# Layer 1: the last convolution in other tile pairs and three bank pairs, filter steps and taps two by two

## The edit

The last convolution takes its tiles in the order 0 to 10, 15, 11 to 14, so its units are (0,1) to (8,9), (10,15), (11,12), (13,14). Units 0 to 4 go to banks 0 and 1, units 5, 6 and 7 to banks 2, 4 and 0; conv0's five units at the head go round three bank pairs. Units follow one another with no free step, from step 30 (32 before). Two filter steps are issued and then two taps.

```diff
-    GAP = TAPS + 1
-    LASTS = 32
+    CONVF = list(range(NT - 5)) + [NT - 1] + list(range(NT - 5, NT - 1))
+    LASTS = 30
...
-            return GAP * (u - ALONE // 2) + TAPS - 1
+            return TAPS * (u - ALONE // 2) + TAPS - 1
...
-            return LASTS + GAP * u + TAPS - 1
+            return LASTS + TAPS * u + TAPS - 1
...
-            return 2 * (u % 2) if u < ALONE // 2 else 0
+            return (2, 4, 0)[u % 3] if u < ALONE // 2 else 0
+
+        def convf_bank(u):
+
+            return (0, 0, 0, 0, 0, 2, 4, 0)[u]
...
-                    if u >= 2:
-
-                        gate(pe, conv0_ev, 2 * u - 2 if u < ALONE // 2 else 2 * u, passed)
+                    if u >= 3:
+
+                        gate(pe, conv0_ev, 2 * u - 4 if u <= ALONE // 2 else 2 * u, passed)
...
             def last_tap(u, t):
                 if t == 0:
-                    if u:
+                    if u == 5:
+                        gate(pe, prod_ready, STEPS, passed)
+                    elif u == 7:
+                        gate(pe, out_ready, 10, passed)
+                    elif 0 < u < 5:
                         gate(pe, out_ready, 2 * u, passed)
-                    else:
+                    elif u == 0:
                         gate(pe, conv0_ev, NT, passed)
                         gate(pe, f_halo, 1, passed)
                         gate(pe, weights_loaded[2], 32, passed)
-                    gate(pe, high_ready, min(u + 3, NP), passed)
-                quadrants(0, WF, t, 2 * u, 2 * u + 1, convf_done)
+                    gate(pe, high_ready, (3, 4, 5, 6, 7, 7, NP, NP)[u], passed)
+                quadrants(convf_bank(u), WF, t, CONVF[2 * u], CONVF[2 * u + 1], convf_done)
 
             def beside(s):
 
-                if s < LASTS:
-                    u, t = ALONE // 2 + s // GAP, s % GAP
-                    if u < NP and t < TAPS:
-                        conv0_tap(u, t)
-                elif (s - LASTS) % GAP < TAPS:
-                    last_tap((s - LASTS) // GAP, (s - LASTS) % GAP)
+                if s < (NP - ALONE // 2) * TAPS:
+                    conv0_tap(ALONE // 2 + s // TAPS, s % TAPS)
+                elif s >= LASTS:
+                    last_tap((s - LASTS) // TAPS, (s - LASTS) % TAPS)
...
-            for s in range(STEPS):
+            def filter_tap(s):
                 p, t = s // TAPS, s % TAPS
...
+                if s == 1:
+                    gate(pe, conv0_ev, ALONE, passed)
...
                 mm.then_inc(fil_done, 1)
+
+            for s in range(0, STEPS, 2):
+                filter_tap(s)
+                filter_tap(s + 1)
                 beside(s)
-            for s in range(STEPS, LASTS + GAP * NP):
+                beside(s + 1)
+            for s in range(STEPS, LASTS + TAPS * NP):
                 beside(s)
...
             def mix(c):
                 dve.wait_ge(convf_done, 4 * (c // 2) + 4)
...
+                ps, n = bank(convf_bank(c // 2) + c % 2), CONVF[c]
```

More of the change, by code:

```diff
@@ L913, in square @@
                     act.wait_ge(tile_squares, c)
-                a(SQ, tile(T, c), ACT.Square, bias=st[:, TT, 11:12], accum_out=sqt[:, c:c + 1]).then_inc(tile_squares, 1)
+                a(SQ, tile(T, CONVF[c]), ACT.Square, bias=st[:, TT, 11:12], accum_out=sqt[:, c:c + 1]).then_inc(tile_squares, 1)
             deviation(XX)
@@ L1161, in mix @@
                 dve.wait_ge(convf_done, 4 * (c // 2) + 4)
-                if c % QT == 0:
-                    dve.wait_ge(scaled, (c // QT + 1) % NQ + 1)
+                if c == 0:
+                    dve.wait_ge(scaled, NQ)
+                ps, n = bank(convf_bank(c // 2) + c % 2), CONVF[c]
                 if c % 2 == 0:
-                    ins = v.scalar_tensor_tensor(tile(T, c), tile(X, c), 1.0, bank(0), ALU.mult, ALU.add, accum_out=ts[:, c:c + 1])
+                    ins = v.scalar_tensor_tensor(tile(T, n), tile(X, n), 1.0, ps, ALU.mult, ALU.add, accum_out=ts[:, n:n + 1])
                 else:
-                    for src, dst, n, _, _ in crossed(c):
-                        ins = v.scalar_tensor_tensor(tile(T, n)[dst], tile(X, n)[dst], 1.0, bank(1)[src], ALU.mult, ALU.add,
+                    for src, dst, n, _, _ in crossed(n):
+                        ins = v.scalar_tensor_tensor(tile(T, n)[dst], tile(X, n)[dst], 1.0, ps[src], ALU.mult, ALU.add,
                                                      accum_out=ts[dst, n:n + 1])
@@ L1178, in blocks @@
                 dve.wait_ge(out_ready, c + 1)
-                v.tensor_reduce(BS[:, c, :], tile(T, c).rearrange("p r (q w) -> p q r w", w=4), mybir.AxisListType.XY, ALU.add
+                v.tensor_reduce(BS[:, CONVF[c], :], tile(T, CONVF[c]).rearrange("p r (q w) -> p q r w", w=4), mybir.AxisListType.XY, ALU.add
                                 ).then_inc(blocks_ready, 1)
```

## The program it belongs to

```python
def _L1_conv_ref(x, w0, b0, w1, b1, w2, b2, w3, b3, wf, bf):
    ...
    pre = x
    x0 = conv2d(x, w0, b0, pad=1)                 # 3x3, 64 -> 64
    x1 = conv2d(x0, w1, b1, pad=1, groups=c)      # depthwise
    m = jnp.mean(x0, axis=(2, 3))
    ...
    out = x1 + x2[:, 0, :, None, None]
    fil = jnp.einsum('oc,bchw->bohw', w3[:, :, 0, 0], out) + b3[None, :, None, None]
    filter_x = fil.reshape(b, c, K * K, h, w)     # 9 filter taps per channel
    ...
    out = jnp.sum(unfold_x * filter_x, axis=2)
    out = jnp.where(out >= 0, out, 0.2 * out)
    out = conv2d(out, wf, bf, pad=1) + pre        # the last convolution
    return out
```

## The kernel as it stood

| | before |
|---|---|
| median of 3 runs | 961.27 us |
| the profiled execution | 959.44 us, span of its slowest core 957.6 us |
| spans of the 8 cores | 939.9 to 957.6 us |
| TensorE matmuls busy | 772.2 us (81%) |
| VectorE busy | 653.4 us (68%) |
| ScalarE busy | 343.4 us (36%) |
| GpSimd busy | 304.2 us (32%) |
| layer 1 filters interleaved, 380 to 564.5 us | granted clock 0.95 to 1.00 |
| last convolution alone, 564.5 to 620 us | TensorE 41.03 of 55.5 us busy, granted clock 0.80 |

### One profiled run, no edit

One profiled execution on the slowest core, in us unless ns is written; L12 is line 12 of the kernel. 1 busy time (PEld: TensorE's weight loads), 2 busy tenths in 40 slices (PEclk: granted clock), 3 DMA queues, 4 the chain that ended last, 5 costly groups with the idle time before them and its releaser, 6 DMA issues. The chain is left out here.

```text
span 957.6 us, 12584 instructions; the slowest of 8 cores (939.9 to 957.6 us)
## 1 busy us (share of the span) xinstructions
PE 772.2 (81%) x4614; PEld 506.6 (53%) x4614; DVE 653.4 (68%) x958; ACT 343.4 (36%) x515; POOL 304.2 (32%) x192
## 2 busy tenths in 40 slices
PE   0467799899969597999999996669599999399970
PEld 0355599799965253454544442258444444287660
DVE  3799996969733439889898744221258999126897
ACT  3478865948405544022211111111121111165451
POOL 0000000000000000697888860030056787002575
PEclk9999999999987698999999997768758999699985
DMA  9000000000035200000000010050044292900014
GB/s 194 1 1 1 1 1 1 1 1 1 1 79 131 47 1 1 1 1 1 1 1 1 1 51 16 1 158 0 1 123 94 61 196 47 151 1 2 1 45 131
DMA packets 30861, 37.10 MB, mean 39 GB/s; under 512 B 8433, under 2 KB 26193, under 8 KB 29170
## 3 DMA queue, kind: packets, MB, share of 16 engines
q1 hardware_dynamic: 28242, 35.56, 16.3%
q10 hardware_dynamic: 2560, 0.74, 1.1%
HBM read 25.91 MB, written 4.19 MB: 31 GB/s over the span
## 5 line engine op out<-in xcount | busy, mean ns | idle before, releaser
L1066 POOL TENSOR_TENSOR lines<-lines,PRE 128x1024 f32<-128x1024 f32 x64 | 153.7, 2402 | 94.8 <-DVE PRE L1157 86.1
L221 DVE TENSOR_TENSOR a_D<-a_iota,a_COORD 128x1024 f32<-128x1024 f32 x96 | 116.5, 1216 | 17.9 <-PE a_P L389 17.9
L314 ACT ACTIVATE a_D<-a_D 128x1024 f32<-128x1024 f32 x96 | 105.3, 1097 | 49.7 <-DVE a_D L221 49.4
L389 PE MATMUL a_P<-a_D 128*128 128x128 f32 x768 | 100.0, 283 | 25.1 <-DVE a_D L539 22.3
L389 PEld LDWEIGHTS a_P<-a_D 128*128 128x128 f32 x768 | 92.3, 193 | 39.8 <-DVE a_D L539 33.8
L1060 POOL MEMSET lines<- 128x1152 f32 x1 | 1.1, 1058 | 319.5 <-POOLq L58 319.5
L1046 PE MATMUL b_P<-b_HIGH,b_W3P 128*128 128x512 f32 x288 | 99.5, 427 | 3.3 <-DVE lines L1157 1.8
L1739 DVE TENSOR_TENSOR WP<-d_P,g_G 128x512 f32<-128x512 f32 x144 | 91.4, 684 | 10.1 <-PE d_P L1677 9.1
L1157 DVE SCALAR_TENSOR_TENSOR PRE<-b_P,b_b3m,b_Y 128x1024 f32<-128x1024 f32 x64 | 81.5, 1281 | 22.2 <-PE b_P L1046 19.8
L960 PE MATMUL b_P<-b_G,b_WF 64*64 64x512 f32 x576 | 79.8, 669 | 14.7 <-DVE lines L1168 14.7
L406 PE MATMUL a_P<-lines,a_XT 128*128 128x128 f32 x768 | 86.5, 275 | 4.5 <-ACT lines L320 3.1
(11 more groups left out here) (291 smaller groups left out, 1039.5 us busy)
## 6 DMA issues: line engine op xcount, KB each, us to landing
WP<-in_w_pairs_dram SPq DMA_DIRECT2D x4, 2080.0 KB, 12.4
a_D<-in_x_dram SPq DMA_DIRECT2D x8, 512.0 KB, 13.2
lines<-in_x_dram SPq DMA_DIRECT2D x8, 512.0 KB, 14.3
out_dram<-lines SPq DMA_DIRECT2D x8, 512.0 KB, 3.2
lines<-lines SPq DMA_DIRECT2D x120, 32.0 KB, 3.7
WP<-in_pairs_dram SPq DMA_DIRECT2D x8, 384.0 KB, 8.1
g_WT<-WP SPq DMA_DIRECT2D x24, 72.0 KB, 4.1
PRE<-in_pairs_dram SPq DMA_DIRECT2D x4, 384.0 KB, 4.7
```

The lines of the kernel that those rows point to most:

```text
L221: return nc.vector.tensor_tensor(D[:, g % UN], bc(iota[:, :].unsqueeze(1).unsqueeze(1), [128, 2, GR, 128]), bc(COORD[:, :, at:at + GR].uns ...
L314: nc.scalar.activation(flat(g), flat(g), ACT.Abs).then_inc(abs_ready, 1)
L389: mm = nc.tensor.matmul(P[:, ROWS[g % 4], 128 * r:128 * r + 128], D[:, g % UN, 0, r, :], D[:, g % UN, 1, r, :], start=True, stop=True)
L1066: nc.gpsimd.tensor_tensor(pair(T, p), pair(T, p), PROD[:, (p * ADDS + t - 1) % NS], ALU.add).then_inc(added, 1)
```

## A guess before measuring

The prediction took TensorE's order to set layer 1's length; nothing gained in the interleaved stretch and 52.4 - 29 = 23 us saved in the tail gave 961 - 23 = 938 us, range 929 to 949.

## On the chip

The kernel now needs 3.5% less time.

The changed kernel takes 929.52 us (median of 4 runs, 926.84 to 931.99), the kernel before beside it 964.38 us; the ratio is 0.9653, 95% interval 0.959 to 0.9716. That lies at the low edge of the predicted range, 8.5 us under the predicted 938. In some executions of these kernels the cores of one die or of both ran at a lower granted clock than the others and took some per cent longer; the ratios leave those executions out, and the last three rows of the table of stages leave out the cores concerned.

What follows compares the result with a forecast made beforehand.

Steps and rivals of the forecast that it cites:

- The main cause: Layer 1's tail: 4.3 us waits for VectorE's sums between four units go away, saving 23 us.
- The tail: End of layer 1: 30 taps run without a wait, 29 us with some at lower clock, instead of 52.4.
- The interleaved filter stretch: Layer 1's filter steps mixed with convolution taps: nothing gained, plus or minus 5 us.
- two by two: Interleaved stretch: halving changes between the two matmul forms saves 36 pairs x 0.34 = 12 us at most.
- six more taps: Interleaved stretch: six taps more lie among the filters, costing 6 x 0.88 = 5 us.
- unit boundaries: Interleaved stretch: TensorE waits for eviction of banks 0 and 1, about 2 to 2.5 us at five or six boundaries.
- The pitch: Interleaved stretch: one step every 2.62 us, 0.34 us of it for changing forms; two and two halves that.
- The strongest way to the other side: Interleaved stretch: boundary waits and lagging GpSimd additions cost over 20 us, lowering the clock; ends at 963 us; no separate chance.

Runs made afterwards that it cites:

- the tail alone: Changed kernel with the old interleaving loop, leaving only tile order and bank pairs, against the kernel before: 927.71 us, ratio 0.9794; again 931.25 us, ratio 0.9802.

## Looking back

### Why the prediction was right, and where it missed

**The main cause was the one named.** Before, the four last units of layer 1's last convolution (nine taps on two tiles each) shared one pair of PSUM banks, and TensorE stood idle for 3.2 to 4.3 us before each of the last three while VectorE emptied it. In the changed kernel they go round three bank pairs, and tiles 10 and 15 are put in one unit so that a unit can run while the last filtered pair is finished; those waits are gone. Shown: the new order and bank pairs alone, with the old interleaving, took 931.25 us, a ratio of 0.980 (0.978 to 0.982), and the same kernel with only the waits put back was at 1.001 (0.999 to 1.003) of the kernel before. The changed kernel itself measured 0.965 and, a second time, 0.970. By the traces the bank pairs did the most of it, though neither they nor the order were run alone: with the old interleaving the last filtered pair was ready 3 us before the unit of tiles 10 and 15 began, so that kernel did not need the new order; in the changed kernel that unit began 3.1 us before the pair was ready.

**The tail: right, but its price was read off a core with a lower clock.** The prediction put it at 26 us for the 30 taps that remain instead of 52.4, at 0.88 us each and without a wait, and allowed 3 us for taps at a lower clock. It is 27.4 us on every core with two more taps in it, at 0.87 us a tap, or 26.0 for the 30; no tap ran at a lower clock. The 52.4 us before were those of the slowest core, whose four units slowed from 7.96 to 11.99 us. The prediction put that down to the clock falling after each wait. That is part of it: on cores whose clock came back to 1.00 the three units behind a wait took 9.5 to 9.7 us, up to 1.7 more than without, and their tail was 49.4 us; the rest, up to 11.99, is a clock that came back to 0.81 only, which waits alone did not bring about on the other cores.

**The interleaved filter stretch: missed.** The prediction booked it at nothing gained, plus or minus 5 us: 12 us saved by issuing filter steps and taps two by two, 5 us for six more taps, and 2 to 2.5 us of waiting at each of five or six unit boundaries. It became 4.0 to 9.9 us longer (from 194.5 to between 198.5 and 204.4). The pitch is shorter, as forecast: 4.87 us for two steps instead of 5.24. But the saving was counted for all 36 pairs. Many steps had no tap beside them and so no change of form to save; the changes fall from 63 to 35, which at 0.34 us makes 10 us instead of 12. The boundaries cost less than booked: three have a wait, where two units meet inside a pair of taps, with 2.4 to 2.8 us each, 7.7 in all. What the sum had no term for is the clock. The cores that stood at 0.50 for 37 us of the stretch took 204.1 to 204.4 us, and those with 20 to 24 us took 198.5 to 201.0, though they waited as long; the kernel before stood there for 7 to 17 us. One more cost showed when the pairs were kept but the units spaced by a free step, so that no boundary fell inside a pair: TensorE waited 10.9 us for VectorE's products instead of 1.1, and the stretch was 5.3 us longer than without pairs. VectorE sums a finished unit before it makes the next product, and inside a pair no tap of TensorE fills that time. In the changed kernel itself those waits were 2.5 to 2.9 us, so they are a small part of its loss.

**So the interleaving brought nothing.** Layer 1 took 272.8 us, and 275.5 to 277.3 in a second trace, with the old interleaving and the new tail; in the changed kernel it took 272.3 to 278.4 over two traces. The six taps moved out of the tail save 32.0 - 27.4 = 4.6 us there, and the filters grew by 4.0 to 9.9. The two kernels were not timed beside each other.

**That the time still fell within the range is in part luck.** Predicted were 23 us from layer 1 and nothing from elsewhere; between the slowest cores of the two traces layer 1 gave 15.9. The other part came from layer 2, which the change does not touch and for which the prediction had no term: 9.3 us in its first convolutions and 7.6 behind them. Three things were seen there. In one pair of traces its first convolutions averaged 69.6 us over the cores with the waits and 65.3 without; but with the waits put back into the changed kernel they stayed at 65.7, so that these 4 us follow the waits is not shown. On cores 0 and 1 of the first trace of the kernel before, core 0 being its slowest, the granted clock stood at 0.81 for most of the time from the tail of layer 1 into layer 2, where other cores of the same execution had 1.00 doing the same work: 41 matmuls in 10 us against 51. Core 0 was so 4 us slower in the tail and 7 us slower behind layer 2's first convolutions; cores 4 and 5 met that clock behind layer 2, where they took 146.5 and 148.2 us against 134 to 141 on the others. In the changed kernel no core of two traces held that clock.

The Trainium skill, "TensorE: Matmul & The Clock Gate", section "Seeing it yourself", describes a peak-current limiter that takes a whole die to 13/16 of TensorE's clock (1.95 GHz) once a third core on it runs dense matmuls. The traces agree on the value, 0.81; they do not agree that the whole die goes together, as cores 0 and 1 stood at 0.81 while 2 and 3 of the same die had 1.00.

**What stays open.** Whether the change keeps the kernel out of the 0.81 clock or merely was not caught in it. The kernel before took 957 to 968 us in two sets of runs and 945 to 955 in two others; the changed kernel was timed beside the first kind only (927 to 932 and 931.5 to 932.3), and the tail alone beside the second kind only (0.979 and 0.980). About 19 us are thus shown to be the waits, and the cores that kept clear of 0.81 agree: they were 19 us faster in the changed kernel, in both comparisons. The 10 to 16 us above that go with the 0.81 clock of the kernel before, and that the change is the reason for its absence afterwards is not shown. Against it speaks that the changed kernel without its pairs, which has no wait in its tail either, had six of eight cores at 0.81 for some 130 us of the filters in its trace.

**The strongest way to the other side** (waits at the unit boundaries and GpSimd's additions falling behind, over 20 us in all, ending at 963 us) did not happen. The filter stretch did get longer, by 4 to 10 us.

### What to carry to other kernels

A bank pair that one engine must empty before the next unit starts costs the whole emptying time when nothing else is left to issue (here 3.2 to 4.3 us a unit); while there is other work it costs little (1.0 us or less), so give spare banks to the stretch at the end of an interleaving, where the other users of PSUM are done. Alternating between two kinds of matmul in blocks of two saves the change of form, but it can take away the slack behind which another engine's work was hidden: count what each wait was hidden behind before removing it. When two alterations come together, time one alone, as here the second was worth nothing. And look at the granted clock of the core whose rows you price from: the prediction's 11.99 us for a unit were 9.65 on most cores.

### What the runs showed of the hardware

A change from 128x128 to 64x64 matmuls and back costs 0.34 to 0.37 us on TensorE (a step of 2.62 us less 1.40 for its filter matmuls and 0.88 for its tap; two steps in 5.24 us one by one and in 4.87 two by two). The Trainium skill, "TensorEngine Tiling (Array Packing)", section "Key Properties", says that changing the tiling mode drains the engine. The traces fit that: the two changes cost the number above, and halving them took 0.37 us off two steps; that the time is a drain they do not show.

A wait of 3 to 4 us can cost more than itself. With the last units of the tail waiting and not waiting, the waits differ by 11.8 us and the time by 17.6. In the kernel before, the windows view of core 0 shows the clock before and behind the last wait of the tail (length; busy time and count of TensorE, its weight loads, VectorE, ScalarE, GpSimd; granted clock, DMA share, GB/s):

```profile
600.00:602.50 2.50, 2.50 (x24) 0.81 (x20) 0.00 (x0) 0.00 (x0) 0.00 (x0) 0.81 0.00 0
...
606.00:612.00 6.00, 5.59 (x28) 1.97 (x32) 0.70 (x3) 0.81 (x2) 0.00 (x0) 0.50 0.01 3
612.00:618.00 6.00, 6.00 (x48) 1.83 (x40) 0.00 (x0) 0.00 (x0) 0.00 (x0) 0.79 0.00 0
```

TensorE had been idle for 3.17 us, until 606.41; then it ran at 0.50, its lower level of 1.2 GHz, and came back to 0.79 only, so this unit took 11.99 us, where the first of the tail took 7.96. On the cores where it came back to 1.00 the same unit took 9.65 us. Shorter waits did it too, on some cores: 2.76 us in the changed kernel (0.50 behind it on core 1, 1.00 on core 3 of the other trace), and 1.96 to 2.34 us in the kernel with spaced pairs.

Layer 2's first convolutions come in two lengths on cores without the 0.81 clock, whatever the kernel: 63 to 66 us, or 70 to 72. In the longer ones the granted clock was 0.50, that is 1.2 GHz, for 33 to 37 us, in the shorter ones for 14 to 17; the difference lies in their last 20 us. With the old interleaving and the new tail five of eight cores had the longer one with the waits put back, and two of eight without them; in the changed kernel none of eight, three of eight in its second trace, and none of eight with the waits put back. What decides it for a core is open.

The same kernel on other chips or in other sets of runs differs by about 1.5%: 945 to 955 us in two sets, 957 to 968 in two others. In the traces of the slower two, four and six cores had stood at 0.81 for 15 to 21 windows of 5 us; in that of one of the faster two none had more than one such window. A ratio is worth most beside a kernel that was timed in the same set.
